# Expert rows loaded as column quarters and transposed by VectorE, six row buffers and three weights buffers

### What is the reference?

```python
x = L0_attn_x
x = x + 0.5 * _L0_ffn_ref(_layernorm(x), Wr, br, W1, b1, W2, b2)
x = x + _L0_attn_ref(_layernorm(x), Wq, Wk, Wv, Wo, qn_w, kn_w)
x = x + 0.5 * _L0_ffn_ref(_layernorm(x), Wr, br, W1, b1, W2, b2)

def _L0_ffn_ref(x, Wr, br, W1, b1, W2, b2):
    scores = einsum('bsd,de->bse', x, Wr) + br
    _, topk_idx = top_k(scores, 2)
    indicator = one_hot(topk_idx, E).sum(-2)
    weights = softmax(where(indicator > 0, scores, -inf))
    for i in range(E):
        xi = x * indicator[..., i:i + 1]
        h = relu(xi @ W1[i] + b1[i])
        out = out + (h @ W2[i] + b2[i]) * weights[..., i:i + 1]

def _L0_attn_ref(x, Wq, Wk, Wv, Wo, qn_w, kn_w):
    q = rms_norm(proj(Wq), qn_w); k = rms_norm(proj(Wk), kn_w); v = proj(Wv)
    attn = softmax(einsum('bhnd,bhmd->bhnm', q, k) * Dh ** -0.5)
    return (attn @ v) @ Wo.T
```

### Which lines change?

The rows of a tile are loaded by four transfers, one for each quarter of 32 columns. Quarter a goes to partitions 32a to 32a+31, with the rows laid so that VectorE's transpose of 32 x 32 blocks leaves the tile as the first layer reads it. A fifth transfer brings the two tags. TensorE's two transposes and their PSUM buffer fall away, and VectorE's copy becomes the transpose. Row buffers are six instead of four (two of them in the arena, four outside it), weights buffers three instead of two, and the weights of tile n+2 are fetched in step n. The last two sends of the first stage, instead of the last one, go behind normalisations of q and k. A batch's inverse root is worked out for six tiles and then for two, instead of for eight. The copies of the projection weights move behind one routing block.

```diff
@@ -47,7 +47,13 @@
 WUSED = B2_AT + 1
 WSTEP = B2_AT + 4
 EPS_LN = 1e-5
-XSLOTS = 4
+XSLOTS = 6
+XOWN = 4
+XFIRST = 2
+Q = 32
+QUARTERS = D // Q
+LANDED = 16 * (QUARTERS + 1)
+WSLOTS = 3
 YSLOTS = 12
 YOWN = 8
 XD = D + 2
@@ -274,7 +280,7 @@
         add = [combines((i,)) for i in sums.get(K, ())]
         if K == 0:
             items = [("split", 4, None), ("split", 5, None), ("turn_qk", 4, 2), ("split", 6, None), ("turn_qk", 5, 3)]
-            items += [("split", 7, None), ("send", NST - 1, None), ("turn_qk", 6, 4), ("turn_qk", 7, 5)] + sum(add, []) + part[:1]
+            items += [("split", 7, None), ("send", NST - 2, None), ("send", NST - 1, None), ("turn_qk", 6, 4), ("turn_qk", 7, 5)] + sum(add, []) + part[:1]
         elif K == 1:
             earlier = norm(norms[0])
             items = evac + earlier[1:2] + turn_o + earlier[2:] + [("turn_x", 8, 4), ("qkv", 8, 5)] + add[0]
@@ -297,7 +303,8 @@
             items = [("turn_x", t, 0)] + evac + wo + turn_o + p[0] + [("qkv", t, at)] + p[1] + [("sums", t, None)] + p[2]
             items += [("qkv", t + 1, at + 2)] + p[3] + [("sums", t + 1, None)] + turn_a + sum(add, [])
             if k == 3:
-                items += rsqrt_of(first, first + BT)
+                root = rsqrt_of(first, first + BT - 2)
+                items = items[:2] + root[:1] + turn_o + root[1:] + items[3:] + rsqrt_of(first + BT - 2, first + BT)
         elif prep:
             t = first + 2 * (k - 4)
             turn_a, wo = out(4, 6)
@@ -353,7 +360,7 @@
         for t in range(b * BT if b else EARLY, (b + 1) * BT):
             items += [("split", t, None)] + turned(t)
         if b == 0:
-            items += [("send", NST - 1, None)] + combines(range(BT, TILES))
+            items += [("send", NST - 2, None), ("send", NST - 1, None)] + combines(range(BT, TILES))
         items += [("general", b, None)]
         items += [x for t in range(b * BT, (b + 1) * BT) for x in (("turn_a", t, 0), ("wo", t, 0))]
         for G in SECOND[:2]:
@@ -528,12 +535,15 @@
         fill_at = sb("fill_at", [P, E], I32)
 
 
-        xs = sb("xs", [P, XSLOTS, SUB, XD])
+        xown = sb("xown", [P, XOWN, ST // Q, Q])
+        tags = sb("tags", [P, XSLOTS, SUB, XD - D])
         xst = carve([P, 2, ST])
-        wbuf = carve([P, 2, WSTEP])
+        wbuf = carve([P, WSLOTS, WSTEP])
         hid = carve([P, 2, HC, ST])
         yt = carve([P, 2, ST])
         more = carve([P, (YSLOTS - YOWN) * SUB, D])
+        xmore = carve([P, XSLOTS - XOWN, ST]).rearrange("p s (b t) -> p s b t", t=Q)
+        xs = [xmore[:, k, :, :] if k < XFIRST else xown[:, k - XFIRST, :, :] for k in range(XSLOTS)]
         own = sb("own", [P, YOWN * SUB, D])
         ys = [own[:, k * SUB:(k + 1) * SUB, :] for k in range(YOWN)]
         ys += [more[:, k * SUB:(k + 1) * SUB, :] for k in range(YSLOTS - YOWN)]
@@ -632,7 +642,6 @@
         xs_in = [sem(f"xs_in{k}") for k in range(XSLOTS)]
         y_out = [sem(f"y_out{k}") for k in range(YSLOTS)]
         y_in = [[sem(f"y_in{f}{c}") for c in range(len(PARTS[f]))] for f in range(2)]
-        xs_turned = sem("xs_turned")
         xst_full = sem("xst_full")
         w_full = sem("w_full")
         h_full = sem("h_full")
@@ -735,8 +744,17 @@
                                 sp.wait_ge(spare_in, 16 * (NST - FULL))
                     if N >= XSLOTS:
                         sp.wait_ge(xst_full, N - XSLOTS + 1)
+                    if f and n < XSLOTS and N % XSLOTS < XFIRST:
+
+                        sp.wait_ge(relu_done, HC * NST + 1)
                     at = sp.value_load(r_at[0:1, n:n + 1], min_val=0, max_val=ROWS - ST)
-                    sp.dma_start(xs[:, N % XSLOTS, :, :], part(xs_dram, at)).then_inc(xs_in[N % XSLOTS], 16)
+                    for a in range(QUARTERS):
+                        sp.dma_start(xs[N % XSLOTS][Q * a:Q * (a + 1), :, :],
+                                     xs_dram[bass.ds(at, ST), Q * a:Q * (a + 1)].rearrange("(b t) d -> t b d", t=Q))\
+                            .then_inc(xs_in[N % XSLOTS], 16)
+                    sp.dma_start(tags[:, N % XSLOTS, :, :],
+                                 xs_dram[bass.ds(at, ST), D:XD].rearrange("(j p) d -> p j d", p=P))\
+                        .then_inc(xs_in[N % XSLOTS], 16)
 
                 def fetch(c):
 
@@ -879,7 +897,7 @@
                         send(0, sent)
                     sent = sent_by(n)
                     beside(PREFIX.blocks[n], PREFIX, link)
-                for n in range(sent, NST - 1):
+                for n in range(sent, NST - 2):
                     send(0, n)
                 for items in pl.blocks:
                     beside(items, pl, alink)
@@ -1080,11 +1098,18 @@
 
                 def turned(n):
                     N = f * NST + n
-                    dve.wait_ge(xs_turned, N + 1)
-                    dve.scalar_tensor_tensor(out=y_at[:, n, :], in0=xs[:, N % XSLOTS, :, D + 1],
-                                             scalar=code[:, n:n + 1], in1=xs[:, N % XSLOTS, :, D],
+                    dve.wait_ge(xs_in[N % XSLOTS], LANDED * (N // XSLOTS + 1))
+                    dve.scalar_tensor_tensor(out=y_at[:, n, :], in0=tags[:, N % XSLOTS, :, 1],
+                                             scalar=code[:, n:n + 1], in1=tags[:, N % XSLOTS, :, 0],
                                              op0=ALU.not_equal, op1=ALU.add)
-                    dve.tensor_copy(xst[:, N % 2, :], bank[4][:, 0:ST]).then_inc(xst_full, 1)
+                    if N >= 2:
+
+                        dve.wait_ge(h_full, HC * (N - 1))
+                    if f and n == 0 and pl is FAST:
+
+                        dve.wait_ge(pv_done, BT * NB - 2)
+                    dve.transpose(xst[:, N % 2, :].rearrange("p (b t) -> p b t", t=Q), xs[N % XSLOTS])\
+                        .then_inc(xst_full, 1)
 
                 def rows(n):
                     N = f * NST + n
@@ -1360,6 +1385,9 @@
                                        ALU.mult, ALU.add))
                 link(dve.tensor_scalar(w8[:, 2, :], w8[:, 2, :], inverse[:, 0:1], 2.0 ** (K_POW - Q_POW), ALU.mult, ALU.mult))
                 link(dve.tensor_scalar(g_scale[:, :], power[:, :], UNSCALE, None, ALU.mult))
+
+            def projections():
+
                 dve.wait_ge(w_turned, 1)
                 dve.tensor_copy(w_qkv[:, :], bank[6][:, 0:3 * D])
                 dve.tensor_copy(w_o[:, :], bank[6][:, 3 * D:4 * D]).then_inc(w_copied, 1)
@@ -1411,6 +1439,7 @@
             aside(ROUTES, ROUTES.blocks[5], link)
             constants()
             aside(ROUTES, ROUTES.blocks[6], link)
+            projections()
             dve.wait_ge(bias_t, 1)
             link(dve.tensor_copy(bias_cols[:, :], bank[7][:, 0:E * (HC + 1)]))
             place_biases(0)
@@ -1436,9 +1465,9 @@
                         if n == G.first and G.pieces:
                             act.wait_ge(planned, G.plan)
                     at = act.value_load(w_at[0:1, n:n + 1], min_val=0, max_val=(E - 1) * WSTEP)
-                    if N >= 2:
-                        act.wait_ge(yt_full, N - 1)
-                    act.activation(wbuf[:, N % 2, 0:WUSED], weights[f][:, bass.ds(at, WUSED)], ACT.Copy)\
+                    if N >= WSLOTS:
+                        act.wait_ge(yt_full, N - WSLOTS + 1)
+                    act.activation(wbuf[:, N % WSLOTS, 0:WUSED], weights[f][:, bass.ds(at, WUSED)], ACT.Copy)\
                         .then_inc(w_full, 1)
 
                 act.wait_ge(bias_in, f + 1)
@@ -1446,17 +1475,21 @@
 
                     act.wait_ge(pv_done, BT * NB - 2)
                 fetch(0)
+                if f == 0:
+                    fetch(1)
                 for n in range(NST):
                     N = f * NST + n
                     for c in range(HC):
                         act.wait_ge(h_full, N * HC + c + 1)
                         act.activation(hid[:, N % 2, c, :], bank[c][:, 0:ST], ACT.Relu,
-                                       bias=wbuf[:, N % 2, B1_AT + c:B1_AT + c + 1]).then_inc(relu_done, 1)
-                    if n + 1 < NST:
+                                       bias=wbuf[:, N % WSLOTS, B1_AT + c:B1_AT + c + 1]).then_inc(relu_done, 1)
+                    if f and n < 2:
                         fetch(n + 1)
+                    if (f == 0 or n) and n + 2 < NST:
+                        fetch(n + 2)
                     act.wait_ge(y_full, N + 1)
                     act.activation(yt[:, N % 2, :], bank[6][:, 0:ST], ACT.Identity,
-                                   bias=wbuf[:, N % 2, B2_AT:B2_AT + 1]).then_inc(yt_full, 1)
+                                   bias=wbuf[:, N % WSLOTS, B2_AT:B2_AT + 1]).then_inc(yt_full, 1)
                     if (f, n) in GATES:
                         gate(PHASES[GATES[f, n]])
 
@@ -1531,15 +1564,6 @@
 
         @block.tensor
         def _(pe):
-            def turn(f, n):
-                N = f * NST + n
-                pe.wait_ge(xs_in[N % XSLOTS], 16 * (N // XSLOTS + 1))
-                if N:
```

(18 more changed lines are left out.)

### What does the profiler show before the change?

The page is one execution under the profiler, slowest core; times in us unless marked ns, Lnnn a source line. Parts: engine busy times, 40 slices in busy tenths (PEclk is TensorE's granted clock), DMA queues, the critical chain, the costliest instruction groups (busy, mean ns, idle before and its releaser), DMA issues.

```text
span 872.2 us, 16533 instructions
## 1 busy us (share of the span) xinstructions
PE 784.7 (90%) x5457; PEld 418.7 (48%) x5457; DVE 467.6 (54%) x1748; ACT 749.1 (86%) x1028; POOL 336.1 (39%) x403
## 2 busy tenths in 40 slices
PE   4399999999899998998899999998889899999993
PEld 3378888888422222222222212322212278888882
DVE  7875522478856575236555555334533566622455
ACT  3348888876799999999999999999999977888882
POOL 2767777756502120002100002100471354777543
PEclk9999999999999999999999999999999999999998
DMA  7723433312101000000000000014011022432543
GB/s 226 177 77 90 119 101 92 123 55 70 45 8 47 1 1 2 1 1 2 1 2 1 1 1 2 1 60 134 29 56 41 26 62 62 128 97 87 161 127 103
DMA packets 65099, 52.79 MB, mean 61 GB/s; under 512 B 7846, under 2 KB 58839, under 8 KB 65008
## 3 DMA queue, kind: packets, MB, share of 16 engines
q1 hardware_dynamic: 55920, 34.73, 14.6%
q0 software_dynamic: 9088, 16.94, 6.0%
HBM read 29.56 MB, written 23.90 MB: 61 GB/s over the span
## 4 chain that ended last, share of the span: by engine, by line
PE 43%; issue 25%; ACT 18%; DVE 7%; POOL 5%; DMA 2%; ACTq 0%; POOLq 0%; SPq 0%; DVEq 0%
ACT arena L1482 17%; PE psum L1569 13%; PE psum L1590 13%; PE psum L1703 5%; PE psum L1689 2%; PE psum L1662 2%; PE psum L1540 2%; POOL sorted_x L827 2%; PE psum L1550 2%; POOL chosen_y L835 1%; POOL sq L844 1%; PE psum L1657 1%; PE psum L1615 1%; PE psum L1626 1%; POOL qh L854 1%
## 5 line engine op out<-in xcount | busy, mean ns | idle before, releaser
L1482 ACT ACTIVATE arena<-psum 128x1024 f32<-128x1024 f32 x512 | 471.7, 1124 | 4.9 <-PE psum L1689 4.8
L1703 PE MATMUL psum<-arena,V 128*16 128x512 f32 x2048 | 270.2, 599 | 2.3 <-DVE oT L1129 1.9
L827 POOL DMA_INDIRECT sorted_x<-XN,dest x128 | 125.1, 977 | 145.8 <-DVE dest L996 108.6
L1453 ACT ACTIVATE arena<-psum,arena 128x256 f32<-128x256 f32 x312 | 138.1, 473 | 27.0 <-PE psum L1569 25.8
L1569 PE MATMUL psum<-arena 128*128 128x256 f32 x624 | 150.0, 384 | 0.1
L1590 PE MATMUL psum<-arena 128*128 128x256 f32 x624 | 148.0, 380 | 0.0
L1689 PE MATMUL psum<-weights 32*128 32x512 f16 x1024 | 101.3, 385 | 41.1 <-ACT arena L1482 36.0
L835 POOL DMA_INDIRECT chosen_y<-own,y_at x108 | 105.8, 980 | 57.9 <-DVE own L1094 31.1
L1569 PEld LDWEIGHTS psum<-arena 128*128 128x128 f32 x624 | 113.7, 192 | 14.6 <-issue 1.6
L1590 PEld LDWEIGHTS psum<-arena 128*128 128x128 f32 x624 | 113.0, 190 | 13.2
L1689 PEld LDWEIGHTS psum<-weights 32*128 32x128 f16 x1024 | 26.0, 91 | 181.9 <-ACT arena L1482 168.1
(11 more groups left out here) (179 smaller groups left out, 762.7 us busy)
## 6 DMA issues: line engine op xcount, KB each, us to landing
xs<-sorted_x SPq DMA_DIRECT2D x78, 130.0 KB
weights<-in_L_ffn_W_dram SPq DMA_DIRECT2D x2, 2048.0 KB, 9.3
weights<-in_L_ffn_W_dram SPq DMA_DIRECT2D x16, 256.0 KB, 6.6
weights<-chosen_y SPq DMA_DIRECT2D x4, 1024.0 KB, 5.4
sorted_x<-zeros SPq DMA_DIRECT2D x23, 130.0 KB, 3.3
X<-in_L_attn_x_dram SPq DMA_DIRECT2D x8, 256.0 KB, 5.2
sorted_x<-XN,dest POOLq DMA_INDIRECT x128, 2.4
weights<-chosen_y SPq DMA_DIRECT2D x1, 2048.0 KB, 8.5
```

What stands on the lines that cost most here:

```text
L827: pool.indirect_dma_start(xs_dram, bass.IndirectOffsetOnAxis(ap=dest[:, k, i:i + 1], axis=0), XN[:, i, :], None).then_inc(scattered[G.g], 16)
L1453: act.activation(hid[:, N % 2, c, :], bank[c][:, 0:ST], ACT.Relu, bias=wbuf[:, N % 2, B1_AT + c:B1_AT + c + 1]).then_inc(relu_done, 1)
L1482: act.activation(probs[:, u % PSLOTS, :], psum[:, at:at + 2, :].rearrange("p b n -> p (b n)"), ACT.Exp, scale=UNSCALE).then_inc(exp_done, 1)
L1703: mm = pe.matmul(bank[6][32 * j:32 * j + VW, :], V[:, b % 2, c, 4 * g + j, :], probs[:, u % PSLOTS, j % 2 * 512:(j % 2 + 1) * 512], start= ...
```

### How long did it take before?

| | |
|---|---|
| median of 3 runs | 872.63 us (872.24 to 873.62) |
| the profiled execution | 874.08 us, its span 872.2 us |
| busy: PE / ACT / DVE / POOL | 784.7 (90%) / 749.1 (86%) / 467.6 (54%) / 336.1 (39%) us |
| DMA | 52.79 MB in 65099 packets, mean 61 GB/s |
| granted TensorE clock | 0.993 of full speed |

### What did the forecast say?

TensorE was taken to bound both expert stages. From 872.6 us, 14.3 us for removed transposes (65 tiles) came off and 2 us for later first tiles was added: 860.3 us, 8 in 10 between 854 and 870.

### Faster or slower?

Slower: a run takes 1.8% more time than it did.

The changed kernel takes 888.74 us (888.34 to 888.85) against 872.81 us for the kernel before in the same comparison: a ratio of 1.0184, 95% interval 1.0171 to 1.0197. It is 1.8% slower. Its profiled execution has a span of 886.5 us.

The account below looks back on a forecast made before the run.

Parts of the forecast that it names:

- taking TensorE's two transposes of the incoming rows away: Both expert stages, TensorE: saves 0.22 us a tile, 14.3 us over 65 tiles, at most 17.2 us over 78.
- would keep the shorter step: Expert stages: ScalarE's four ReLUs, bias and weights copy, 3.43 us, fit the 3.66 us step with little slack.
- the smaller pieces a price on the DMA engines: Row loads on 16 engines: a tile's pieces cost 1.4 us instead of 0.6, staying under the step.
- the half price for a small piece: Row loads: a small piece was taken at half the 36 ns per packet of before.
- five transfers instead of one 1 us at the start of each stage: First tiles of each expert stage: their rows come later, about 1 us a stage, 2 us together.
- The prediction's way to a slower time: Row loads: small pieces cost 36 ns each, 2.9 us a tile, rows come late, about 885 us; slower 0.12.
- The reordering in the attention stage: Attention stage: sends and split root lie beside ScalarE's exponentials and were given nothing.

### Why was the prediction wrong?

**The main cause.** The kernel became 15.9 us slower because SyncE, which issues the loads of rows in one fixed order with the fetches and the zero stores, was given five transfers a tile instead of one. A tile then holds it for 3.2 us or more instead of 1.2, against a step of 3.67 us. With the four quarters brought by one transfer, in the same number of 128-byte pieces but from wrong places of the tile's rows, the kernel took 859.4 us instead of 888.7. With whole rows merely split into five transfers the kernel before took 884.2 us instead of 872.8.

**How issue time became waiting.** Even the average of 3.44 us a tile, measured between tiles 14 and 30, fits a step of 3.67, so it was not a rate limit. At the groups of tiles SyncE waits until rows are scattered or zero stores have landed, and its lead is gone. Before, it regained it at 1.2 us a tile: from tile 17 it was four tiles ahead of TensorE, as far as four buffers allow, and over the whole run it stood 51 times (166.7 us) until one came free. After, it gains 0.2 to 0.5 us a step and stood so 5 times only (4.3 us). From tile 20 to 29 it was two tiles ahead where six buffers allow six, and it is still behind when it comes to the fetch of the sent rows, the load that brings back the experts' results. That fetch went out at 173.95 us instead of 159.61, and in the second stage at 828.66 instead of 810.68. VectorE does its work in a fixed order too: it stood 11.5 and 12.5 us at the combining that needs these rows, with the transposes that TensorE needs behind it. Six buffers made it worse, as the fetch stands behind two more loads: with four buffers instead of six the changed kernel took 878.9 us. With the fetch put four steps earlier, and nothing else changed, it was 868.5 us, which is faster than the kernel before (ratio 0.9946, 0.9922 to 0.997). Another 6.8 us lie at tiles 12 and 13 of the first stage. Eight zero stores stand between the loads there, and the rows of tile 13, the first of the last group, wait for them. From the load of tile 11 to that of tile 12 SyncE needed 6.7 us instead of 4.7. Whole rows in five transfers show the same, with a step of 7.15 us at tile 13.

**The clock.** TensorE's granted clock fell to 0.50 of full speed, the 1.2 GHz level, within the two waits of about 10 us and stayed there for the first 4.3 and 6.1 us of work behind them; a first layer took 3.78 us instead of 1.89. That added some 5 us: the steps of tiles 29 and 71 took 5.85 and 6.81 us instead of 3.67.

**Point by point.**

- That taking TensorE's two transposes of the incoming rows away is worth 0.22 us a tile was right: the step fell from 3.89 to 3.67 us (3.66 predicted). With one transfer for the quarters, where most of the new waits are gone, 859.4 us came out, near the 860.3 predicted, but in part by luck: 3.9 us of that gain are the attention stage's, which the prediction put at nothing.
- That ScalarE (3.43 us of work a tile) would keep the shorter step was right. VectorE's transpose takes 0.44 us against 0.42 for the copy.
- The prediction gave the smaller pieces a price on the DMA engines, 1.4 us a tile instead of 0.6, and found that it fits. The pieces were indeed cheap: 0.6 us more a tile. This part was right, though the half price for a small piece was an assumption.
- The step that failed is the price of issuing them. The prediction gave five transfers instead of one 1 us at the start of each stage, 2 us in all. The start cost almost nothing: the first layer of the first tile began at 58.8 us instead of 58.6. Later in the stages they cost about 32 us, 25.6 behind the late fetches, with six row buffers and the clock in it, and 6.8 at tiles 12 and 13. It priced the row loads only as something that the tiles wait for, and never looked at what else SyncE issues behind them. The trace of before had the signs: an issue of 0.377 us, and combining that began 6 us after its fetch was issued, without a wait, so that a later fetch had no room.
- The prediction's way to a slower time named 885 us, close to the 888.7, but by luck, as the runs refute its mechanism: small pieces that cost as much as large ones and fill the step. The queue's packets cost 20 ns on average instead of 36, and with the small pieces kept in one transfer the loss was gone.
- The reordering in the attention stage (the last sends and the inverse root), given nothing, gave 3.6 us: with it alone the kernel before took 869.2 us instead of 872.8, and ScalarE's idle time before its exponentials fell from 4.9 to 1.9 us. ScalarE was busy for 457.9 of the 460 us from 240 to 700 us, and the prediction gave work laid beside it nothing to win.

The sum in the profiled executions: -16.7 for the shorter steps, -3.9 for attention, +25.6 for the late fetches with the clock behind them, +6.8 at tiles 12 and 13, and 2.6 in other steps make +14.4, against a span that grew by 14.3 us. The 2.6 is what was left over and has no run of its own. That zero stores and loads alone make up the 6.8 us was not isolated by a run either; TensorE's clock was also at 0.50 for 3.1 us of that work.

The Trainium skill, in DMA: Bandwidth & Descriptors, section "Issuing engines are not separate DMA queues", says that the sequencer's time to start a transfer is usually small beside the transfer. Here it was not small, and the measurement decides: five issues held SyncE 3.2 us a tile, while their packets held each DMA engine for about 1.2 us (an estimate from the queue's share: 0.6 before and 0.6 more).

### What carries over to other kernels?

When a change turns one transfer into several, price the issuing engine as well: time per tile from its own timeline, and how long it needs to regain its lead after each wait. Then list what else that engine issues in the same order, and who waits for it; a deeper prefetch puts more in front of it, so the rare large fetch has to move forward when the depth grows. A stage in which one engine is 99% busy (457.9 of 460 us here) can still hold some microseconds of idle time between its instructions, and its idle column says how many.

### What did the runs show of the hardware?

- An issue on SyncE took 0.32 us for a transfer of 32 partitions with 8 pieces each and 0.38 us for one of 128 partitions with 2; with what lies between, each further transfer held SyncE about 0.5 us (1.2 us a tile with one, 1.8 with two, 3.2 with five). The pieces' size hardly mattered: one transfer of 128 partitions with 8 pieces of 128 bytes each took 0.37 us too.
- 2.5 times as many packets for the same bytes raised the DMA engines' time on SyncE's queue by 37% only (2037 to 2794 us).
- VectorE's transpose of 128 x 256 floats in 32 x 32 blocks took 0.438 us, about as long as its copy from PSUM of that size (0.418 us).
- After 9.8 and 10.2 us without a matmul TensorE's clock was granted at 0.50 for the first 4.3 and 6.1 us of work. A shorter wait can do it too: with the fetch put four steps earlier a wait of 3.75 us was followed by a first layer of 3.78 us instead of 1.89. Waits of 2.1 and 2.5 us with one transfer for the quarters were followed by a granted clock of 1.00.
